# Masking the banded attention: one engine's selects in place of another engine's matmuls

### What is the reference?

```python
q = apply_rope(proj(query, Wq, bq)) * Dh ** (-0.5)     # Dh = 16
k = apply_rope(proj(key, Wk, bk))
scores = jnp.einsum('bhqd,bhkd->bhqk', q, k)            # (16, 16, 256, 256)
rel = kv_idx - q_idx
mask = (rel > 0) | (rel < -128)
probs = jax.nn.softmax(jnp.where(mask, neg, scores), axis=-1)
out = jnp.einsum('bhqk,bhkd->bhqd', probs, v)
```

### Which lines change?

The two masking matmuls of each step go, with their table and its load, and the first score matmul now opens the accumulation. The maxima keep their masks. Behind the exponential GpSimd runs one select for each of the three blocks, where it ran one for the third block alone; the counter that `values` waits for rises with the last of them. No other stream is touched.

```diff
@@ loads
-                sp.dma_start(key_masks[:, 0:2 * P], a["L1_masks"][:, 0:2, :].rearrange("p a n -> p (a n)"))\
-                  .then_inc(weights_in[1], 16)
@@ scores_and_maxima
-                    if causal_band:
-                        for b_ in range(2):
-                            mm(SC[:, b_, 0:S], ident16[:, :], key_masks[:, :], start=True, stop=False)
@@ score
-                                  start=not second and (kt == 1 or not causal_band),
+                                  start=not second,
@@ mask, on GpSimd
                 if causal_band:
-                    own = pr[:, g % 2, 2 * jp:2 * jp + 2, S:SPAN]
-                    nc.gpsimd.affine_select(own, own, [[0, 2], [1, P]], ALU.is_ge, 0.0, base=0, channel_multiplier=-1)\
-                        .then_inc(asem["band"], 1)
+                    bands = pr[:, g % 2, 2 * jp:2 * jp + 2, :].rearrange("p j (b n) -> p j b n", n=P)
+                    for block, later in ((0, 1), (1, -1), (TT, 1)):
+                        last = nc.gpsimd.affine_select(bands[:, :, block, :], bands[:, :, block, :],
+                                                       [[0, 2], [later, P]], ALU.is_ge, 0.0, base=0,
+                                                       channel_multiplier=-later)
+                    last.then_inc(asem["band"], 1)
                     return
```

More of the change, by code:

```diff
@@ L90, in flamingo_kernel @@
     masks = lb("max_masks", [P, 3 * P], F16)
-    key_masks = lb("score_masks", [P, 2 * P], F16)
     expert_out = nc.dram_tensor("expert_out", (EXPERT_ROWS, D), F32, kind="Internal").ap()
@@ L114, in flamingo_kernel @@
     weights_in = [sem("a0_weights_in"), sem("a1_weights_in")]
-    WEIGHTS_IN = [16 * 9, 16 * 14]
+    WEIGHTS_IN = [16 * 9, 16 * 13]
     buffers_set = sem("a_buffers_set")
```

### What did one profiled run look like?

The page is one execution under the profiler, slowest core; times in us unless marked ns, Lnnn a source line. Parts: engine busy times, 40 slices in busy tenths (PEclk is TensorE's granted clock), DMA queues, the critical chain, the costliest instruction groups (busy, mean ns, idle before and its releaser), DMA issues.

```text
span 1742.7 us, 45165 instructions
## 1 busy us (share of the span) xinstructions
PE 1575.6 (90%) x16664; PEld 1225.8 (70%) x16664; DVE 1241.0 (71%) x3676; ACT 1001.6 (57%) x1742; POOL 825.2 (47%) x1076
## 2 busy tenths in 40 slices
PE   4799999889899999999999678999887799999997
PEld 3456666448788888888888445666554489898874
DVE  5888888857546655656677679998988356857768
ACT  5578877666345544545533355676654458777752
POOL 4356657777500010000064455554577253677765
PEclk9899999989999999999999889999999889999999
DMA  6545556232365445355363443332334456899954
GB/s 201 126 121 140 120 107 141 54 108 88 86 208 188 152 150 200 128 193 182 119 177 124 98 90 83 71 64 61 67 81 130 171 165 218 270 293 295 314 170 145
DMA packets 297597, 257.01 MB, mean 147 GB/s; under 512 B 197935, under 2 KB 270043, under 8 KB 296104
## 3 DMA queue, kind: packets, MB, share of 16 engines
q1 hardware_dynamic: 271144, 168.81, 36.4%
q0 software_dynamic: 26240, 85.32, 14.8%
HBM read 102.94 MB, written 107.74 MB: 121 GB/s over the span
## 4 chain that ended last, share of the span: by engine, by line
PE 59%; DVE 18%; POOL 7%; issue 7%; ACT 5%; DMA 2%; SPq 0%; POOLq 0%; DVEq 0%; ACTq 0%
PE ps L1883 17%; PE ps L1914 9%; PE ps L2399 6%; PE ps L1080 5%; PE ps L2374 4%; PE ps L1115 3%; PE ps L1156 3%; PE ps L2342 3%; DVE a_masked_scores L1533 2%; DVE a_qT L1538 2%; POOL routed L852 2%; DVE x_res L887 2%; PE ps L2359 1%; PE ps L2411 1%; DVE m_hidden L2037 1%
## 5 line engine op out<-in xcount | busy, mean ns | idle before, releaser
L1883 PE MATMUL ps<-m_xT,m_w_halves 128*128 128x256 f16 x3360 | 414.8, 274 | 0.0
L1883 PEld LDWEIGHTS ps<-m_xT,m_w_halves 128*128 128x128 f16 x3360 | 329.8, 98 | 39.5 <-ACT a_probs L1305 0.4
L1305 ACT ACTIVATE a_probs<-ps 128x1024 f32<-128x1024 f32 (+1 forms) x256 | 234.7, 917 | 160.0 <-PE ps L1115 157.1
L1914 PE MATMUL ps<-m_w_halves,m_hiddenT 128*128 128x256 f16 x1680 | 230.9, 274 | 9.0 <-DVE m_hiddenT L2042 6.4
L1968 ACT ACTIVATE m_hiddenT<-m_hidden 128x256 f16<-128x256 f32 x280 | 116.4, 416 | 212.2 <-DVE m_hidden L2037 212.2
L1439 POOL TENSOR_TENSOR a_probs<-a_probs,a_half_above 128x512 f32<-128x512 f32 x128 | 164.8, 1289 | 131.9 <-ACT a_probs L1305 131.3
L1838 POOL DMA_DIRECT2D expert_out<-m_y x40 | 29.1, 727 | 382.4 <-DVE m_y L2025 190.5
L2042 DVE TENSOR_TENSOR m_hiddenT<-m_hidden,m_hiddenT 128x256 f16<-128x256 f32 x280 | 120.2, 429 | 124.4 <-ACT m_hiddenT L1968 124.1
L1538 DVE TENSOR_REDUCE a_qT<-ps 128x4 f16<-128x1024 f32 x128 | 156.6, 1223 | 46.6 <-PE ps L1124 45.5
L1115 PE MATMUL ps<-a_Q,a_K 32*128 32x256 f16 (+1 forms) x2048 | 156.3, 265 | 35.3 <-DVE a_qT L1538 24.0
L1914 PEld LDWEIGHTS ps<-m_w_halves,m_hiddenT 128*128 128x128 f16 x1680 | 163.5, 98 | 32.9 <-DVE m_hiddenT L2042 11.2
(11 more groups left out here) (315 smaller groups left out, 3117.8 us busy)
## 6 DMA issues: line engine op xcount, KB each, us to landing
routed<-m_zeros POOLq DMA_DIRECT2D x32, 768.0 KB
r_space<-routed SPq DMA_DIRECT2D x48, 512.0 KB
routed_out<-m_y SPq DMA_DIRECT2D x48, 512.0 KB
r_w_load<-in_L_w SPq DMA_DIRECT2D x24, 896.0 KB, 7.0
dispatched<-r_x_halves SPq DMA_DIRECT2D x10, 1024.0 KB, 4.8
expert_out<-m_y POOLq DMA_DIRECT2D x40, 256.0 KB, 2.6
a_ctx_in<-in_ctx SPq DMA_DIRECT2D x32, 256.0 KB, 2.9
m_experts_load<-in_L_experts SPq DMA_DIRECT2D x18, 384.0 KB, 3.6
```

Of the source, the lines that this page charges most:

```text
L1305: A(pr[:, g % 2, 2 * jp:2 * jp + 2, :], SC[:, :, 0:SPAN], ACT.Exp, scale=1.0 / math.sqrt(DH)).then_inc(asem["ex"], 1)
L1883: last = mm(psum[:, v % HB, m * CH:(m + 1) * CH], wh[u][:, ws_, m, d_ * F0 + f_ * P:d_ * F0 + (f_ + 1) * P], xT[:, q % XB, xs_ * KT + d_, ...
L1914: last = mm(down_of(q, t), hT[:, hs_, f_, t * P:(t + 1) * P], wh[u][:, ws_, 2, f_ * D:(f_ + 1) * D], start=f_ == 0 and k == 0, stop=f_ == ...
```

### What were the times without the change?

| | before |
|---|---|
| median of 3 runs | 1743.25 us |
| the profiled execution's own time | 1744.4 us |
| its span | 1742.7 us |
| TensorE matmul (PE) busy | 1575.6 us, 90% |
| VectorE (DVE) busy | 1241.0 us, 71% |
| ScalarE (ACT) busy | 1001.6 us, 57% |
| GpSimd (POOL) busy | 825.2 us, 47% |

### What was expected?

In the second attention TensorE and VectorE were taken as almost level, with GpSimd becoming the limit from 1250 us on. A loss of 17 us less a gain of 8 made 9 us more: 1752 us, range 1735 to 1769.

### Faster or slower?

The kernel now needs 1.1% more time.

The changed kernel takes 1760.89 us (median of 4 runs, 1756.83 to 1766.02) against 1742.23 us for the kernel before beside it: a ratio of 1.0108 with a 95% interval of 1.0085 to 1.013, or some 19 us slower. The forecast was 1752 us with a range of 1735 to 1769. The profiled execution took 1760.1 us, with a span of 1758.4.

What follows compares the result with a forecast made beforehand.

Steps and rivals of the forecast that it cites:

- Up to sequence 10, 19 us of TensorE's work go, of which 8 become time: Second attention up to 1250 us: PE saves 19 us, but VectorE idles only 26 of 246, so 8 us are gained.
- Up to sequence 10 GpSimd has room, so this part gains: Second attention up to 1250 us: the selects add 74 us to GpSimd's 124 of 246, which it has room for.
- From 1250 us on GpSimd is full and the stretch grows by 15 to 17 us: Steps with scatters: selects add 33 us to GpSimd's 84 of 102, values wait, the stretch grows about 15, counted as 17.
- The strongest way to the other side: Scatter gaps overlap selects, GpSimd's late work drains behind the attention: last stretch about level, first gains 12 us, time 1731 us.
- The 2 us that I put on top: From 1250 us on: 17 us counted where about 15 was worked out, since GpSimd can't always run ahead.

### Why the prediction came out as it did

The change takes two masking matmuls a step from TensorE in the second attention and gives GpSimd two more selects a step. It was forecast to cost 9 us (1752 us); it cost 19 (1760.9 us, ratio 1.0108, interval 1.0085 to 1.013), just over the 1% line. The direction and the range held, but in part by luck. Up to the end of sequence 10 a gain of 8 us was forecast, and in the profiled executions these sequences took 8.1 us more; in sequences 11 to 15 a loss of 17 us was forecast, and they took 8.9 us more. The two errors, 16 and 8 us, have opposite signs and partly cancel. Below, "early" is sequences 0 to 5 and "late" is 11 to 15.

**The main cause is the added selects on GpSimd.** With the selects added and the matmuls kept, the kernel took 1764.3 us against 1740.7 of before, 24 us more. The loss is made in two places, which single runs separate. With the new masking in sequences 0 to 3 alone, where GpSimd also gathers expert rows, the kernel took 1751.5 us against 1741.2: 10 us more. With the old masking put back in sequences 11 to 15, where GpSimd also scatters, the changed kernel took 1752.5 us in place of 1760.9: 8.4 us less. With the new masking in sequences 4 to 10 alone it was level with before (1741.5 against 1740.7).

**"Up to sequence 10, 19 us of TensorE's work go, of which 8 become time": the size held in total, not in its place.** Without the matmuls, and with nothing in their place, the kernel took 1734.4 us, 6 us less (8 by the ratio). But in that run's profiled execution sequences 0 to 10 took only 2.4 us less than before, and the early ones 1.1 us more. VectorE was near its limit, as argued: in the early stretch of that run it is busy 119.6 of 132.5 us. A second eater of the saving was not in the sum: the granted TensorE clock went from 0.94 to 0.88 early and from 0.97 to 0.87 late, a larger share of the time at 1.2 GHz and a smaller one at 2.4, and TensorE's busy time in the attention fell by 12 us (303 to 291), not by 28. The Trainium skill (TensorE: Matmul & The Clock Gate, What's actually happening) says that the clock is set by how busy the array has been recently. By that rule, thinning TensorE's work costs clock, and the trace agrees.

**"Up to sequence 10 GpSimd has room, so this part gains": this step failed.** The new masking in sequences 0 to 3 alone cost 10 us. The room was there: GpSimd was busy 104 of 143 us in the early stretch. But a share says nothing of the order. Each set of three selects takes 1.16 us in place of 0.42, and the last gather of a sequence stands behind one; VectorE wants its rows at the head of the next sequence. Its wait for them rose from 6.8 to 12.2 us, VectorE's maxima stood behind it, and TensorE waited 17.8 us in place of 10.6 for those, at a lower clock (0.85 in place of 0.94 over the early stretch). With the gathers issued one step earlier, the new masking in sequences 0 to 3 cost 2.7 us (1734.95 against 1732.3) in place of 10. What the reading missed is that this wait was already on the edge: the same move takes 10 us off the kernel before (1732.3 against 1742.6), a wait of 4.8 us at its longest that the trace of before shows. As the move helps both versions, it repairs an old weakness more than it undoes the change: with it in both, the change still costs 16.6 us, and the early stretch still grows by 5.1 us where it grew by 11.8. So the late gathers are a part of the early cost, and how large a part isn't settled. In sequences 4 to 10, without gathers, the gain didn't come either: there ScalarE's wait for row statistics that GpSimd makes behind the selects rose from 0.2 to 3.2 us.

**"From 1250 us on GpSimd is full and the stretch grows by 15 to 17 us": the mechanism right, the size too large.** GpSimd was full: its selects waited 12.9 us for exponentials before and 0.2 us after, with 106 us of work and 6.4 us of gaps ahead of the scatters in a stretch of 115.5 us, and TensorE's values waited 5.0 us for selects where they had not waited at all. With the selects added and the matmuls kept, that stretch grew by 10.6 us at a granted clock of 0.91, so the lower clock of the changed kernel there (0.79) isn't needed for the loss. Yet the stretch grew by 8.9 us, and putting the old masking back in it returned 8.4. I had added 33 us of selects to 84 and set the 117 us against 102. GpSimd's busy time rose by only 27.7 us (78.3 to 106.0), since three selects in a row take 1.16 us and not three times 0.418. And the 102 us were a window between two round times: from the first exponential of sequence 11 to the end of the attention the kernel before took 106.6 us, beside which even 117 would have been 10 more and not 15. The 2 us that I put on top, because GpSimd works in order, no run shows.

**The strongest way to the other side** was a late stretch about level and a gain of 12 us up to sequence 10, a figure that had no working behind it. Neither came: GpSimd didn't drain behind the attention, and the gain isn't there even without gathers and scatters.

What stays open: with the gathers early in both versions the change costs 16.6 us; sequences 0 to 3 account for 2.7 and 11 to 15 for about 8. Sequences 4 to 10 alone cost nothing, so some 5 us belong to no single part. In the two profiled executions the attention itself is 10.3 us longer (339.5 to 349.8), and 7 us of the 17.3 between their spans lie ahead of it and behind it, where the work is the same but for one load. So the 5 us may be the spread between executions, but that isn't shown.

### What carries over to other kernels?

Before moving work to an engine with idle time, look at what stands behind it in that engine's own stream and who waits for it: an in-order stream delays everything behind the added instruction, and a transfer issued just in time turns late first. Price the giver by its co-limiter, and the receiver stretch by stretch: here an average of 47% hid one stretch where it would be full and one where it would be late. Count the giver's saving at the clock that it will have with less work. A long wait for a transfer in the old trace is worth mending first; here issuing the gathers one step earlier gained 10 us by itself.

### What did the runs show of the hardware?

Some VectorE instructions ran long while GpSimd worked. In the changed kernel's timeline an operation on 128x8 elements took 2.26 us, while the other one of its line took 0.32 (start, length):

```profile
1046.01 2.26 DVE L189 SCALAR_TENSOR_TENSOR neg_mean_rstd<-mean_var,rstd 128x8 f32<-128x8 f32 x1
1046.52 1.28 POOL L1456 TENSOR_TENSOR a_q_rotated<-a_q_rotated,a_q_swapped 128x512 f32<-128x512 f32 x1
1047.74 1.15 POOL L1429 TENSOR_SCALAR_AFFINE_SELECT a_probs<-a_probs 128x256 f32<-128x256 f32 x3
```

The additions of gathered rows on VectorE (two inputs in SBUF) had a median of 0.485 us in the kernel before and 0.618 in the changed one, with a longest of 2.12 us against 1.41. The maxima of 128x256, which read PSUM and SBUF, kept their 418 ns (419 after). The Trainium skill (GPSIMD Engine Reference, Key points) says that GpSimd shares its SBUF interfaces with VectorE and contends with instructions that have two SBUF inputs; the rows agree. Over the attention VectorE's busy time rose from 305.8 to 310.7 us, so this is a small part of the loss at most. With the new masking in sequences 0 to 3 and the gathers one step earlier, the additions still had a median of 0.618 us and the change cost only 2.7 us. No run took this contention alone.

Taking matmuls away lowered the granted clock: with the two matmuls a step gone and nothing else changed it fell from 0.97 to 0.87 in the late stretch, where TensorE had been busy 87.9 of 106.6 us, and from 0.94 to 0.88 in the early one (113.5 of 131.4 us), while in the middle, where it had been busy 101.6 of 109.4 us, it stayed at 0.95. These are single executions.

Three selects of 128x256 in a row took 1.16 us together, where one alone took 0.42: behind another one a select cost 0.37 us.
